# Expert blocks counted from the end of the rows, and rotary halves exchanged by plain transfers of SP

## What was changed

**Blocks from the end.** A region has 128 more rows, and an expert's rows begin at its row 128 (DVE adds 128 to each row number). Its blocks are counted back from its last row; the first one may reach into the 128 rows ahead of it. Only those are blanked: one transfer of 2 MB, which SP starts at the beginning of the program, behind its loads. ACT's 16 transfers are gone, and `account` waits once, for the first tile. In the experts POOL now loads its two blocks as SP does, by a row number in a register and one plain transfer. The plan's arithmetic on DVE and PE is another (two more small matmuls, some steps more on DVE); SP and POOL wait for its third step.

**Rotary halves.** `swap_pairs` is new on SP: when the sines of a rope are ready, two plain transfers of 128 KB copy `rot_b` into `swapped` with even and odd partitions exchanged. POOL then adds `swapped` in three accumulating transfers a batch: the keys (256 KB), ropes 1 and 2 (512 KB), ropes 3 and 4 (512 KB). `rot_b` and `swapped` have a place for each of the five ropes. In the frames SP's swap stands between `spread_rows` and `store_rows`; for batch 0 it stands ahead of all frames.

```diff
-REGION = TOKENS
+REGION = TOKENS + 4 * P
...
+def third(i):
+    return (i + 1) // 2
...
 # SP, attention
                     if L is layers[0]:
-                        sp.dma_start(routed[E * REGION:XROWS, :]...
+                        sp.dma_start(routed[NO_ROWS:XROWS, :]...
                                      nothing[:, 0:D]).then_inc(pads_zero, 16)
+                        ahead = routed[0:E * REGION, :].rearrange("(e r) d -> e (r d)", e=E)[:, 0:STRIPE]
+                        sp.dma_start(ahead.rearrange("e (c n) -> e c n", n=BLANK),
+                                     nothing[0:E, :].unsqueeze(1).broadcast_to([E, STRIPE // BLANK, BLANK]))\
+                            .then_inc(pads_zero, 16)
+                def swap_pairs(b, i):
+                    sp.wait_ge(*S.at("sine_ready", L.ropes * b + i + 1))
+                    if later(b):
+                        sp.wait_ge(*S.at(f"summed{third(i)}", 16 * b))
+                    for n in range(2):
+                        sp.dma_start(swapped[n:P:2, i, :], rot_b[1 - n:P:2, i, :])\
+                            .then_inc(S[f"swapped{third(i)}"], 16)
...
+                        for b, i, use in ropes_of(L, frame.steps):
+                            swap_pairs(b, i)
...
+                if L.ffn:
+                    for i in range(L.ropes):
+                        swap_pairs(0, i)
                 body()
 # PE, scores
-                    for r in (L.ropes * b, L.ropes * b + g + 1):
-                        pe.wait_ge(*S.at(f"swapped{r % RING}", 32 * (r // RING + 1)))
+                    pe.wait_ge(*S.at("summed0", 16 * (b + 1)))
+                    pe.wait_ge(*S.at(f"summed{1 + g // 2}", 16 * (b + 1)))
 # DVE, sines
-                    if r >= RING:
-                        dve.wait_ge(*S.at(f"swapped{r % RING}", 32 * (r // RING)))
+                    if later(b):
+                        dve.wait_ge(*S.at(f"swapped{third(i)}", (64 if i else 32) * b))
 # ACT
-                        if L is layers[0]:
-                            for k, lt in at_slot(frame, (2, 6, 10, 14)):
-                                blank_next(k, lt)
 # POOL
-                    for n in range(2):
-                        pool.dma_start(to[n:P:2]..., rot_b[1 - n:P:2, r % RING, :],
-                                       accum_op=ALU.add).then_inc(S[f"swapped{r % RING}"], 16)
+                    pool.wait_ge(*S.at(f"swapped{n}", (64 if n else 32) * (b + 1)))
+                    pool.wait_ge(*S.at("cosine_ready", L.ropes * b + 2 * n + 1))
+                    to = qT[:, b % 2, 4 * n - 4:4 * n, :] if n else keyT[:, b % 2, :, :]
...
+                    pool.dma_start(to..., come..., accum_op=ALU.add).then_inc(S[f"summed{n}"], 16)
...
-                    for i in range(L.ropes):
-                        add_swapped(0, i)
+                    for n in range(3):
+                        add_swapped(0, n)
                     root(1)
...
-                    if L is layers[0]:
-                        pool.wait_ge(blanked[lt], 16 * (k + 1))
+                    if L is layers[0] and tile == 0:
+                        pool.wait_ge(pads_zero, 32)
...
-                        pool.indirect_dma_start(
-                            rows_in[:, g % XSLOTS, b, :], None, routed,
-                            bass.IndirectOffsetOnAxis(rows_at[:, c:c + 1], 0))...
+                        at = pool.value_load(block_rows[0:1, c:c + 1], min_val=0, max_val=XROWS - P)
+                        pool.dma_start(rows_in[:, g % XSLOTS, b, :], routed[bass.ds(at, P), :])...
```

More of the change, by code:

```diff
@@ L455, in build @@
         tail_step = sem("tail_step")
-        blanked = [sem(f"blanked{n}") for n in range(4)]
         prep = sem("prep")
@@ L770, in tail_step @@
                         pe.matmul(misc[:, 0:E], mk[:, B_ONE:B_ONE + P], mk[:, B_BASE:B_BASE + E], start=False, stop=False)
-                        last = pe.matmul(misc[:, 0:E], mk[:, B_ONE:B_ONE + P], earlier[:, :], start=False, stop=True)
+                        last = pe.matmul(misc[:, 0:E], mk[:, B_ONE:B_ONE + P], earlier[:, 0:E], start=False, stop=True)
                     last.then_inc(S["misc_full"], 1)
@@ L897, in experts @@
                 pe.wait_ge(*layers[2 * number].signals.at("picked", TILES))
-                pe.matmul(ps[0:E, BANK_XT, 0:NBLOCKS], earlier[:, :], mk[:, B_ONE:B_ONE + NBLOCKS],
+                for n in range(2):
+                    pe.matmul(ps[0:E, BANK_XT, n * NBLOCKS:(n + 1) * NBLOCKS], earlier[:, n:n + E],
+                              mk[:, B_ONE:B_ONE + NBLOCKS], start=True, stop=True)
+                pe.matmul(ps[:, BANK_Y + 1, E:2 * E], mk[:, B_ONE:B_ONE + P], earlier[:, 0:E],
                           start=True, stop=True).then_inc(S["count_full"], 1)
@@ L1050, in sines @@
                     at = T_FFN + (T if i else 3 * T)
-                    r = L.ropes * b + i
-                    if r >= RING:
-                        dve.wait_ge(*S.at(f"swapped{r % RING}", 32 * (r // RING)))
-                    to = [rot_b[:, r % RING, n * T:(n + 1) * T] for n in range(2)]
+                    if later(b):
+                        dve.wait_ge(*S.at(f"swapped{third(i)}", (64 if i else 32) * b))
+                    to = [rot_b[:, i, n * T:(n + 1) * T] for n in range(2)]
                     rotated(b, i, side_of(L, use), to, tb[:, at:at + T], "sine_ready")
@@ L1172, in tail_step @@
                             dve.wait_ge(*S.at(f"sent{lt}", 64 * k))
-                        dve.tensor_copy(row_at[:, lt, :], place[:, :]).then_inc(S["place_step"], 1)
+                        dve.tensor_scalar(row_at[:, lt, :], place[:, :], float(P), None, ALU.add).then_inc(S["place_step"], 1)
                 def combine(b, par):
@@ L1238, in experts @@
                 S = moe[number]
-                count = ps[0:E, BANK_XT, 0:NBLOCKS]
+                count = ps[0:E, BANK_XT, 0:2 * NBLOCKS].rearrange("e (n c) -> e n c", n=2)
                 end = ps[0:E, BANK_HT, 0:NBLOCKS]
@@ L1261, in experts @@
+                dve.tensor_scalar(chosen[0:1, 1, :], chosen[0:1, 1, :], short_by[0:1, 0:1], float(P), ALU.add, ALU.add)\
+                    .then_inc(S["end_step"], 1)
                 dve.wait_ge(*S.at("plan_full", 1))
-                dve.scalar_tensor_tensor(block_row[:, :], block, 0.0, plan[:, 1, :], ALU.add, ALU.subtract)\
+                dve.scalar_tensor_tensor(region_row[:, :], block, float(P), plan[:, 1, :], ALU.mult, ALU.add)\
                     .then_inc(S["plan_step"], 1)
```

108 lines of the change are left out of this document (54 added, 54 removed).

## The computation

```
h = rmsnorm(layernorm(x)); qkv = h @ qkv_w + qkv_b          # 16 heads of 64, 4 key heads
q, k = rope(q), rope(k)                                     # x1*cos - x2*sin, x1*sin + x2*cos
y = softmax(q k / 8, causal, 128 back, with a sink) @ v
x1 = x + y @ proj_w + proj_b
h2 = rmsnorm(x1)
topv, topi = top_k(h2 @ gate_w + gate_b, 4); gw = softmax(topv)
x1 + sum over the 4 experts of gw * (silu(g) * u) @ W_down  # [u, g] = h2 @ W_up
```

## The kernel as it stood

| | us |
|---|---|
| median of 3 runs | 1367.88 |
| lowest, highest | 1364.82, 1372.32 |
| the profiled execution, time | 1374.12 |
| its span, first to last instruction | 1372.3 |

### Its profile

One profiled execution on the slowest core, in us unless ns is written; L12 is line 12 of the kernel. 1 busy time (PEld: TensorE's weight loads), 2 busy tenths in 40 slices (PEclk: granted clock), 3 DMA queues, 4 the chain that ended last, 5 costly groups with the idle time before them and its releaser, 6 DMA issues.

```text
span 1372.3 us, 23277 instructions
## 1 busy us (share of the span) xinstructions
PE 1009.0 (74%) x6906; PEld 710.3 (52%) x6906; DVE 806.2 (59%) x2096; ACT 570.7 (42%) x2204; POOL 790.2 (58%) x1020
## 2 busy tenths in 40 slices
PE   2969788797735893599999947989888884689300
PEld 2646565564524773356666635656556553577200
DVE  4747777775531442378788637888888764143122
ACT  0535454454502441255565622655555461344100
POOL 3325587665577512657775314477877757751476
PEclk9889999998957997599999977999999996799755
DMA  7778999977613432011111103454543321343222
GB/s 181 144 166 178 197 206 202 192 159 163 142 51 102 133 101 62 21 36 32 36 41 32 24 16 62 105 124 90 129 99 84 66 55 49 109 134 99 69 63 59
DMA packets 121814, 137.75 MB, mean 100 GB/s; under 512 B 16864, under 2 KB 96992, under 8 KB 121696
## 3 DMA queue, kind: packets, MB, share of 16 engines
q1 hardware_dynamic: 86928, 57.99, 15.8%
q0 software_dynamic: 24064, 44.07, 15.2%
q10 hardware_dynamic: 10704, 34.21, 12.1%
HBM read 57.24 MB, written 58.07 MB: 84 GB/s over the span
## 4 chain that ended last, share of the span: by engine, by line
PE 38%; DVE 12%; POOL 9%; issue 7%; DMA 2%; ACT 1%; POOLq 1%; DVEq 0%; ACTq 0%
PE ps L931 6%; PE ps L820 5%; POOL shared L1719 4%; PE ps L838 4%; PE ps L950 4%; PE ps L733 3%; PE ps L855 3%; PE ps L793 3%; DVE top L1101 3%; PE ps L759 2%; DVE shift L1104 2%; PE ps L942 2%; PE ps L921 2%; DVE pT L1109 2%; DVE xr L1184 1%
## 5 line engine op out<-in xcount | busy, mean ns | idle before, releaser
L1373 ACT ACTIVATE prob<-ps,shift 128x128 f32<-128x128 f32 (+1 forms) x768 | 312.8, 422 | 165.0 <-DVE shift L1104 162.5
L1101 DVE TENSOR_REDUCE top<-ps 128x4 f32<-128x512 f32 (+1 forms) x192 | 182.7, 952 | 64.7 <-PE ps L793 32.2
L838 PE MATMUL ps<-tb,prob 128*128 128x128 f32 x1152 | 170.5, 285 | 1.5 <-DVE pT L1109 1.0
L1628 POOL TENSOR_TENSOR yT<-yraw,spread 128x1024 f32<-128x1024 f32 (+1 forms) x48 | 82.5, 1720 | 152.3 <-DMA spread<-turned 150.9
L838 PEld LDWEIGHTS ps<-tb,prob 128*128 128x128 f32 x1152 | 130.3, 144 | 70.5 <-issue 60.6
L1373 ACT ACTIVATION_READ_ACCUMULATOR prob<-ps,shift 128x1 f32 x768 | 158.7, 207 | 0.0
L1109 DVE COPY pT<-ps 128x512 f32<-128x512 f32 x192 | 131.4, 684 | 42.4 <-PE ps L838 42.2
L1610 POOL DMA_INDIRECT routed<-row_out,row_at x128 | 132.9, 1038 | 27.1 <-issue 26.6
L855 PE MATMUL ps<-pT,v 128*64 128x256 f32 x768 | 114.7, 405 | 23.3 <-issue 14.9
L1395 ACT ACTIVATE yraw<-ps 128x256 f32<-128x256 f32 x128 | 49.1, 383 | 184.6 <-PE ps L855 152.8
L793 PE MATMUL ps<-keyT,qT 64*128 64x256 f32 (+1 forms) x1024 | 125.5, 366 | 0.0
(11 more groups left out here) (156 smaller groups left out, 1902.9 us busy)
## 6 DMA issues: line engine op xcount, KB each, us to landing
routed<-nothing ACTq DMA_DIRECT2D x16, 2048.0 KB, 13.6
qT<-rot_b POOLq DMA_DIRECT2D x128, 128.0 KB, 4.2
spread<-turned SPq DMA_DIRECT2D x64, 256.0 KB, 4.7
answers<-yraw SPq DMA_DIRECT2D x48, 256.0 KB, 2.3
shared<-in_w_up SPq DMA_DIRECT2D x32, 256.0 KB
qT<-routed SPq DMA_DIRECT2D x96, 64.0 KB, 2.0
keyT<-rot_b POOLq DMA_DIRECT2D x32, 128.0 KB, 3.2
shared<-in_w_down SPq DMA_DIRECT2D x32, 128.0 KB
```

The costliest lines, as they stand in the source:

```text
L838: last = pe.transpose(ps[:, BANK_SIDE + bank, h * P:(h + 1) * P], prob[:, s % 4, h, c * P:(c + 1) * P], ident)
L1101: dve.tensor_reduce(top1[:, s % 2, :], score_view(L, s, lt), AX.X, ALU.max, negate=True)\
L1373: last = act.activation(prob[:, s % 4, h, 0:keys(lt)], score_view(L, s, lt)[:, h, :], ACT.Exp, bias=shift[:, lt % 2, one:one + 1], accum_o ...
```

## Expected

The first attention was taken as bound by transfers landing late because 32 MB of zeros share their DMA engines. -48.7 + 10 + 1 + 0 + 1 = -36.7 us gave 1331 against the median of 1367.88, range 1316 to 1350.

## Timing with the edit

Change in run time: -3.3%.

The changed kernel takes **1321.8 us** in the median of four runs (1318.4 to 1328.7), beside 1367.3 for the kernel before: a ratio of 0.967, 95% interval 0.962 to 0.972. In a second set of six runs, beside other versions, the median was 1325.8 and the ratio 0.969 (0.965 to 0.973). Forecast were 1331, with a range of 1316 to 1350, and "faster".

The account below looks back on a forecast made before the run.

Parts of the forecast that it names:

- The blanks go: First attention's body: without ACT's blanks sharing the DMA engines it takes what the third layer's takes, -48.7 us.
- The twin's measure: First attention's body minus the third layer's, same code without blanks: 359.7 - 311.0 = 48.7 us, taken as the gain.
- the bounds of 33.9 and 73.9: First body's gain: from below PE's extra waits for `yT`, 33.9 us; from above POOL's extra waits for `spread`, 73.9.
- The start: Before the first scores: the 2 MB blank stands ahead of batch 0's swaps on SP's queue and delays `root(1)`, +10 us.
- The lower end of +1: Start: if swaps don't wait for the blank, POOL comes to `root(1)` only a little later, +1 us instead of +10.
- The third layer's start: Third layer, before its body: the halves' longer way through SP's swaps delays `root(1)` by 1 us, bounds 0 to +3.
- Swaps and additions in the frames: Attention bodies: POOL's fewer issues gain nothing and the halves' longer way is covered, 0 us; ends -3 to +8 a body.
- Experts and plan: Experts: the plan's added steps are covered, POOL's block loads bring the first groups 0.3 to 1 us later, twice; +1 us.
- Swaps not held by the blank: Rival, start: SP's queue lets swaps pass or the zeros go faster, +1 instead of +10; 1322 us, chance 0.17.
- The new traffic costs what traffic cost before: Rival, both bodies: the swaps' added DMA share costs 12 to 20 us each; 1345 to 1371 us, chance 0.11.
- One packet's wait: Rival, first body: stores wait only one blank packet, so removing blanks gives at most 16 us; 1364, no change, chance 0.04.
- Slower, the swaps take the blanks' place: Rival, both bodies: swaps on SP's queue delay the 8 KB store to 8.2 us in all tiles; 1429 us, chance 0.03.

Follow-up runs that it names:

- (a): The changed kernel with its 2 MB blank issued on SP behind batch 0's ten swaps instead of ahead of them: 1325.4 us.
- the ten additions: The changed kernel with POOL's three additions a batch cut into ten of 128 KB, SP's swaps kept: 1338.9 us, ratio 0.977 to the kernel before; again 1337.9.

## Afterwards

### Why the prediction was right, and where it was not

**The blanks go (-48.7): right.** The blocks alone gave -48.5, and blanks put into the third layer made that body as slow. What a small transfer lost to the zeros is mostly the rest of the blank under which it was issued (last section). The twin's measure was the right one to take between the bounds of 33.9 and 73.9: a second run of the same code in the same trace holds every wait at once, the ring's and the clock's too.

**The start (+10): the sign and the place right, the size too large, the reason wrong.** The blank landed at 33.0 and not 34.8, the last halves at 38.4 and not 41, `root(1)` ended at 40.3 and not 43.5. The step that failed is "does a transfer on SP's queue wait for those ahead? ... so yes", which rested on L610's late landing behind the loads. The swaps were late with the blank on another queue as well: with it on ACT's the start was 44.8. L610 may have been late for the same reason, since the engines were full then; that wasn't tried. The lower end of +1, "if the swaps don't wait for the blank", could therefore not have come true by another queue. The term for the swaps came out near, by luck: the last halves were there 5.4 us behind the blank, where the sum had 6.2 (34.8 to 41), but it had the time of 1.31 MB at the engines' rate, and what the run shows is SP's slow issues, the last one at 34.6.

**The third layer's start (+1): nothing.** From the start of the last sines to the end of `root(1)` before: 833.54 + 2.36 - 830.19 = 5.71 us. Now, DVE's last sines and POOL:

```profile
784.42 0.87 DVE L1068 SCALAR_TENSOR_TENSOR rot_b<-ps,bias_col,tb 128x256 f32<-128x256 f32 x2
...
786.49 0.89 POOL L1546 DMA_DIRECT2D qT<-swapped  x1 [3.45 <-DMA swapped<-rot_b]
788.17 0.86 POOL L1546 DMA_DIRECT2D qT<-swapped  x1 [0.79 <-DMA swapped<-rot_b]
788.73 1.36 POOL L1576 TENSOR_TENSOR rstd<-powers,minus_half 128x4 f32<-128x4 f32 x1
```

790.09 - 784.42 = 5.67 us. It lies at the lower end of its bounds; the long way of the halves took just the time that POOL's ten issues had taken. The middle attention and what lies between took 2 us less, on which I had no term; no run was made for it.

**Swaps and additions in the frames (0): too small a gain.** The cover held: PE waited for no addition in the first body, and the stores kept their 1.3 us. An addition of 512 KB landed after 5.1 us in the median, where I took 5 and the estimate beside it was 3.2. But "POOL's relief is worth at most PE's waits for it ... one wait of 3.4 us ... so I count nothing" undercounted, as far as the runs tell: some 3 us a body in the mean, at the end of the bounds (-3), and 6.4 in the execution that was profiled. If so, waits of PE for POOL by name aren't all that a relieved POOL is worth; which other path it took is open.

**Experts and plan (+1): +1.9 in the profiled execution,** which is within what these stages differ by among the kernels with the change's experts (159.1 to 162.1 and 219.6 to 220.9). POOL's plain loads were not tried alone.

**The sum.** -51.2 by the spans, -36.7 forecast. The 14.5 between them are 3.4 in the start, 2.6 in the first body, 3.0 in the middle and third start, 6.4 in the third body, less 0.9 in the experts. Of these, 5.2 are the choice of executions: the one profiled before lay 6.2 us above its median, the one after 1.0. What is left, 1331 - 1321.8 = 9 us, can be made up of the start's 3.4 and of POOL's relief, some 3 us in each of two bodies. As executions of the changed kernel differ by up to 16 us (1318.3 to 1333.9), that split isn't shown.

**The rivals.** *Swaps not held by the blank*: fell, the start lost 6.6. *The new traffic costs what traffic cost before*: fell in this kernel, and was right for the other half of it, since beside zeros the swaps cost 9.0 us in the first body and the kernel 1.3%; here traffic cost by what it met and not by its share. *One packet's wait*: fell, -48.5 for the blanks. The Trainium skill, "DMA: Bandwidth & Descriptors", section "Queues, rings and completion order", counts some 9 to 17 descriptors to a packet, where I had taken one row of the blank; the rival's price was too low by its own page. An estimate from that figure, 9 to 17 rows of 0.33 us, is 3 to 5.6 us for a wait, so that the store's 6.8 us more did not speak as clearly against it as the prediction has it; what does is that the stores landed with the end of a blank (last section). *Slower, the swaps take the blanks' place*: fell, the store landed in 1.3 us in both bodies, where 1.15 us more for each tile would have decided.

### What to carry to other kernels

Where the trace holds the same code twice, once with and once without a suspected load, the difference of the two stretches is the best price of that load; here it came out to 0.3 us, nearer than the 7 us by which bodies of one kernel differ allow one to count on, where sums over waits lay 15 us low and 25 high. Two halves of a change may not add: the swaps cost 9 us beside the zeros and without them brought 2.8, which is within the spread, so a new transfer is to be priced with the traffic that it will meet. A large transfer should start when nothing that is waited for is in flight, since another queue doesn't get a small one past it.

### What the runs showed of the hardware

**A small transfer issued under a large one landed about when the large one did, on whichever queue.** In the change the first swap, issued at 22.15, landed after 10.6 us at 32.8, and the blank at 33.0, both on SP's queue. With the blank on ACT's queue the first swap landed at 31.1 (22.34 and 8.8) and the blank at 30.6. POOL's additions under the blank of the blocks-only kernel took 8.9 to 9.6 us, where the first ones of the kernel before took 3.5 to 3.6. The frames of the kernel before show what the stores there waited for: tile 0's, issued at 64.12, landed after 9.4 us at 73.5, the blank of 57.41 after 16.3 at 73.7. Of the eight stores issued under a blank for which the trace has both landings, seven landed between 0.2 us ahead of that blank and 0.8 behind it. So a store's 8.2 us are mostly the rest of a blank. The Trainium skill, "DMA: Bandwidth & Descriptors", section "Queues, rings and completion order", says that a transfer's semaphore is counted up by a write that an engine lets through only behind all its earlier writes, across its queues. These landings agree with that, on SP's queue and on ACT's. Why nearly the whole blank counts as earlier, no run here shows.

**SP issues more slowly under a large transfer.** An issue of a 128 KB swap took 0.47 to 0.93 us ahead of the blank in (a), up to 2.58 us under the blank in the change, and up to 2.54 with the blank on ACT's queue. Why is not shown.

**The same code in one execution takes 307 or 318 us.** Three things go along with it in the rows of the ten additions above, for the bodies of 306.9 and of 317.8: the granted clock (0.96 and 0.94), PE's busy time for the same 1949 matmuls (270.4 and 276.0) and DVE's for the same 630 instructions (242.0 and 247.5). DVE's time has a visible part in all kernels: an operation on 128x4 numbers with two inputs in SBUF takes 164 ns in the median, and where it meets POOL's multiply `yT` it ends only with that (the change: minimum, median and maximum in ns of the line, then one meeting, 2.22 us, on DVE and on POOL):

```profile
L1128 DVE TENSOR_TENSOR shift<-top,neg_sink x128: 161/164/3102, 47.0 to 1078.8; 128x4 f32<-128x4 f32 x128
...
95.71 2.22 DVE L1128 TENSOR_TENSOR shift<-top,neg_sink 128x4 f32<-128x4 f32 x1
...
95.56 2.34 POOL L1647 TENSOR_TENSOR yT<-yraw,spread 128x1024 f32<-128x1024 f32 x1 [7.30 <-DMA spread<-turned]
```

The operation ends at 97.93, the multiply at 97.90. How often DVE meets `yT` differs from body to body. The three lines that were seen to be held so, L1128, L1137 and L1045, took 17.8 and 24.8 us in the two bodies of ten additions, the longer body the more; but 21.5 and 23.3 in the change's bodies of 308.4 and 304.6, the shorter one the more. So these meetings alone don't make the spread; what does is open.
